# Attention 0 on 64-row tiles with two heads stacked in 128 partitions, cross attention 0's scores on 32-row tiles in a new order

### Which function is being tuned?

```python
x = x + attn0(layernorm(x))        # causal self-attention: 8 batches x 16 heads x 512x512 scores
    # logits = einsum('bqhd,bkhd->bhqk', q, k); upper triangle -inf; * 1/sqrt(16); softmax; @ v; @ out_w
x = x + xattn0(layernorm(x), ctx)  # cross attention on a context of 64 rows: scores = einsum('blhe,bshe->bhls', q, k), softmax, @ v, @ We
x = x + ffn0(layernorm(x))         # attention 1 (not causal), then a router, a dense MLP and 8 experts
...                                # layer 1: attention 2 (causal, with ALiBi), gated cross attention, SwiGLU
```

### Which lines change?

Attention 0 becomes "paired" as attention 1 is: two heads in 128 partitions, each score matmul on a tile of 64 rows, the even head into the first bank of a unit and the odd head into the second. Causal widths (128, 256, 384, 512) now pass through the paired path, and the rows of the maximum move from the stack to a matmul of their own. In cross attention 0 each float32 score matmul takes 32 rows (two heads) and 128 columns; two query tiles are scored in one step over four banks, one bank to each group of rows, and the plan of the steps is rewritten. The order of the MLP's opening steps changes too.

```diff
-                paired = not causal
+                paired = not alibi
...
                 def places(width, r):
                     per = 512 // width if width != 384 else 1
+                    if paired:
+                        return lambda i: (2 * r + i % 2, (i // 2) * width)
...
# exp, on TensorE: a matmul of keys and queries, then one of the maxima, for each head
                                 for i, j in enumerate(hs if paired else ()):
                                     rows = slice(64 * (j % 2), 64 * (j % 2) + 64)
-                                    nc.tensor.matmul(ps[:, 2 * bank + i, :], Ks[b % 2][rows, 2 * g + j // 2, kt * P:(kt + 1) * P],
-                                                     Qs[b % 2][rows, 2 * g + j // 2, :], start=True, stop=False)
+                                    k, o = at(i)
+                                    nc.tensor.matmul(ps[:, k, o:o + w], Ks[b % 2][rows, 2 * g + j // 2, kt * P:(kt + 1) * P],
+                                                     Qs[b % 2][rows, 2 * g + j // 2, q0[kt]:S], start=(o == 0), stop=False,
+                                                     skip_group_check=True)
...
-                                    last = nc.tensor.matmul(ps[:, 2 * bank + i, :], all_max[rows, :],
-                                                            max_rows[b % 2][rows, 2 * g + j // 2, :], start=False, stop=True)
+                                    last = nc.tensor.matmul(ps[:, k, o:o + w], all_max[rows, :],
+                                                            max_rows[b % 2][rows, 2 * g + j // 2, q0[kt]:S], start=False, stop=True,
+                                                            skip_group_check=True)
...
# max, on TensorE
+                                    last = nc.tensor.matmul(ps[:, k, o:o + w], Qs[b % 2][rows, 2 * g + j // 2, qt * P:(qt + 1) * P],
+                                                            Ks[b % 2][rows, 2 * g + j // 2, 0:w], start=(o == 0), stop=True,
+                                                            skip_group_check=True)
+                                for k in range(2 * bank, 2 * bank + 2) if causal and paired else ():
+                                    last = diagonal(k, len(hs) // 2 * w, w, w - P, mask_q)
...
# on VectorE, once in the stage's opening
-                                if paired and arg == (1, 1, QT - 1):
+                                if paired and arg == (1, int(norm_twice), QT - 1):
                                     nc.vector.memset(all_max[:], MAXS)
                                     for i in range(2):
                                         last = nc.vector.memset(max_rows[i][:], 0.0)
...
# cross attention 0: plan
-                    for n in range(4 * B + 10):
-                        b, t = n // 4, n % 4
-                        if b < B:
-                            step("scores", b, t, unit_no=n % 2)
...
+                    for b in range(B + 1):
+                        for t in (0, 2):
+                            n = 4 * b + t
+                            if n >= 3:
+                                side("turn", (n - 3) // 4, (n - 3) % 4)
+                            if b < B:
+                                step("scores", b, t)
+                            if t == 0 and b + 1 < B:
+                                side("rows", b + 1)
+                            if t == 2 and b:
+                                side("mix", b - 1)
+                            if 2 <= n < 4 * B + 2:
+                                side("turn", (n - 2) // 4, (n - 2) % 4)
+                            if b < B:
+                                step("exp", b, t)
...
+                            if b < B:
+                                step("exp", b, t + 1)
...
+                            if b < B:
+                                step("sums", b, t)
...
# cross attention 0: scores, on TensorE (G = 4 groups of 32 rows)
-                                take(u, C["shift_done"], n)
-                                for c in range(NC):
-                                    last = nc.tensor.matmul(unit(u)[:, c * J * SC:(c + 1) * J * SC],
-                                                            qT[b % 2][:, c, t * P:(t + 1) * P], Kd[b % 2][:, c, :],
-                                                            start=True, stop=True)
+                                take("scores", C["shift_done"], 2 * n)
+                                for i in range(2):
+                                    for c in range(NC):
+                                        for g in range(G):
+                                            rows, at = slice(32 * g, 32 * g + 32), (2 * i + c) * 2 * SC
+                                            last = nc.tensor.matmul(ps[:, g, at:at + 2 * SC],
+                                                                    qT[b % 2][rows, c, (t + i) * P:(t + i + 1) * P],
+                                                                    Kd[b % 2][rows, c, :], start=True, stop=True)
...
# the MLP's opening
-                front = [step for step in whole if step[0] in ("norm", "rows", "logits")]
+                front = [("norm", 0, None), ("rows", 0, 0), ("norm", 1, None), ("logits", 0, 0), ("rows", 1, 0), ("logits", 1, 0)]
...
# the columns of attention 0's query and key weights
-        "L0_attn_wqk": lay(heads_inner(i["L0_attn_qkv_w"][:, :2 * D])), "L0_attn_wv": lay(i["L0_attn_qkv_w"][:, 2 * D:]),
+        "L0_attn_wqk": lay(heads_paired(i["L0_attn_qkv_w"][:, :2 * D])), "L0_attn_wv": lay(i["L0_attn_qkv_w"][:, 2 * D:]),
```

More of the change, by code:

```diff
@@ L395, in places @@
                     per = 512 // width if width != 384 else 1
+                    if paired:
+                        return lambda i: (2 * r + i % 2, (i // 2) * width)
                     return lambda i: (2 * r + i // per, (i % per) * width)
                 def unit_view(r, n, width):
+                    if paired:
+                        return ps[:, 2 * r:2 * r + 2, 0:n // 2 * width].rearrange("p e (k w) -> p e k w", w=width)
                     if width == 384:
@@ L793, in _ @@
                                     rows = slice(64 * (j % 2), 64 * (j % 2) + 64)
-                                    last = nc.tensor.matmul(ps[:, 2 * bank + i, :], Qs[b % 2][rows, 2 * g + j // 2, qt * P:(qt + 1) * P],
-                                                            Ks[b % 2][rows, 2 * g + j // 2, :], start=True, stop=True)
+                                    k, o = at(i)
+                                    last = nc.tensor.matmul(ps[:, k, o:o + w], Qs[b % 2][rows, 2 * g + j // 2, qt * P:(qt + 1) * P],
[3 more added lines that the diff above has]
+                                    last = diagonal(k, len(hs) // 2 * w, w, w - P, mask_q)
                                 for i, j in enumerate(() if paired else hs):
@@ L880, in _ @@
                                 to = Pt[(b * 16 + g * 4 + kt + 1) % 3]
-                                nc.scalar.activation(to[:, hs[0]:hs[-1] + 1, 0:w], unit_view(bank, len(hs), w), ACT.Exp,
+                                heads = to[:, hs[0]:hs[-1] + 1, 0:w]
+                                if paired:
+                                    heads = heads.rearrange("p (k e) w -> p e k w", e=2)
+                                nc.scalar.activation(heads, unit_view(bank, len(hs), w), ACT.Exp,
                                                      scale=1.0 / math.sqrt(HD)).then_inc(A["exp_done"], 1)
@@ L1001, in _ @@
                                 if paired:
-                                    cols = Mx[g][:, 0:4 * QT].rearrange("p (e j t) -> p e j t", e=2, j=2)[:, :, hs[0] // 2, qt]
+                                    cols = Mx[g][:, 0:4 * QT].rearrange("p (e j t) -> p e j t", e=2, j=2)[
+                                        :, :, hs[0] // 2:hs[-1] // 2 + 1, qt]
                                 else:
@@ L1051, in cross_weights @@
         def cross_weights(wq_d, wk_d, wv_d, wo_d, kmask_d, bias):
-            NC, J = D // P, P // HD
+            NC = D // P
             tile = tiles_of(lanes[0])
-            w = {"wq": tile(DC, D), "wk": tile(DC, D), "wv": tile(DC, D), "wo": tile(NC, D), "kmask": tile(J * SC),
+            w = {"wq": tile(DC, D), "wk": tile(DC, D), "wv": tile(DC, D), "wo": tile(NC, D), "kmask": tile(2 * SC),
                  "bq": tile(NC), "bk": tile(NC), "bv": tile(D), "bo": tile(D), "ctx": tile(D)}
@@ L1067, in cross_attention @@
             NC = D // P
-            J = P // HD
+            G = P // 32
             HC = H // 2
@@ L1077, in cross_attention @@
                 ctxT = sb(st, tag + "ctxT", [P, DC, P])
-                Kd = [sb(st, f"{tag}Kd{i}", [P, NC, J * SC]) for i in range(2)]
+                Kd = [sb(st, f"{tag}Kd{i}", [P, NC, 2 * SC]) for i in range(2)]
                 Vd = [sb(st, f"{tag}Vd{i}", [P, HC, 2 * HD]) for i in range(2)]
@@ L1115, in plan @@
                     side("values", 0)
-                    for n in range(4 * B + 10):
```

(67 more changed lines are left out.)

1 line of the change is left out of this document (added).

### What did one profiled run look like?

How to read it: one execution, slowest core, us unless ns; L and a number is a source line. 1 busy time by engine, 2 the same in 40 slices (tenths; PEclk the granted TensorE clock), 3 DMA queues, 4 the chain that set the end, 5 groups by cost and what they waited for, 6 DMA issues and landing times. The chain is left out here.

```text
span 3006.3 us, 39221 instructions
## 1 busy us (share of the span) xinstructions
PE 2775.5 (92%) x15306; PEld 1624.4 (54%) x15306; DVE 1564.8 (52%) x2590; ACT 1098.0 (37%) x1439; POOL 618.6 (21%) x786
## 2 busy tenths in 40 slices
PE   6999998987899998699989999899999899999999
PEld 3444544553233322366668888445555567776555
DVE  4667775876788888433111111277776454452322
ACT  2444444542555655312112222144444434331110
POOL 1333434441123221100400000212110122220000
PEclk8899999999999999799999999989999999999999
DMA  6424421200011111210135555425343100000000
GB/s 88 51 36 55 68 30 38 59 18 29 29 52 52 60 37 37 66 56 14 56 110 184 185 184 189 61 37 68 40 68 42 45 3 23 12 0 8 14 14 21
DMA packets 150861, 168.27 MB, mean 56 GB/s; under 512 B 25692, under 2 KB 137692, under 8 KB 150684
## 3 DMA queue, kind: packets, MB, share of 16 engines
q1 hardware_dynamic: 145800, 151.79, 22.7%
q0 software_dynamic: 4912, 14.42, 1.5%
HBM read 85.93 MB, written 24.90 MB: 37 GB/s over the span
## 5 line engine op out<-in xcount | busy, mean ns | idle before, releaser
L1005 DVE TENSOR_REDUCE a1Mx<-ps 128x2 f32<-128x1024 f32 x256 | 306.4, 1211 | 47.4 <-PE ps L794 42.9
L881 ACT ACTIVATE a1Pt<-ps 128x1024 f32<-128x1024 f32 x256 | 256.6, 1022 | 161.3 <-PE ps L772 161.1
L1005 DVE TENSOR_REDUCE a0Mx<-ps 128x4 f32<-128x512 f32 (+2 forms) x192 | 197.5, 1039 | 90.9 <-PE ps L754 89.6
L1005 DVE TENSOR_REDUCE a2Mx<-ps 128x4 f32<-128x512 f32 (+2 forms) x192 | 197.3, 1040 | 71.8 <-PE ps L754 71.6
L840 PE MATMUL ps<-xnT,lane 128*128 128x512 f32 x384 | 194.5, 633 | 15.5 <-DVE a0parts L1026 4.9
L881 ACT ACTIVATE a0Pt<-ps 128x1024 f32<-128x1024 f32 (+1 forms) x192 | 164.0, 879 | 114.1 <-PE ps L777 112.7
L881 ACT ACTIVATE a2Pt<-ps 128x1024 f32<-128x1024 f32 (+1 forms) x192 | 164.1, 880 | 105.3 <-PE ps L754 105.3
L2399 ACT ACTIVATE e_hT<-ps,e_b 128x256 f32<-128x256 f32 x184 | 77.1, 470 | 290.1 <-PE ps L2362 290.1
L754 PE MATMUL ps<-mask_q,identb 128*128 128x128 bf16 (+2 forms) x704 | 177.2, 252 | 0.0
L2371 PE MATMUL ps<-e_w,e_hT 128*128 128x256 f32 x736 | 165.0, 382 | 11.7 <-ACT e_hT L2399 11.7
L2362 PE MATMUL ps<-e_xsT,e_w 128*128 128x256 f32 x736 | 164.4, 382 | 2.6 <-DMA e_w<-L_ffn_W 2.6
(11 more groups left out here) (326 smaller groups left out, 5035.0 us busy)
## 6 DMA issues: line engine op xcount, KB each, us to landing
e_w<-L_ffn_W SPq DMA_DIRECT2D x46, 1024.0 KB, 7.5
a0Q<-a0parts SPq DMA_DIRECT2D x64, 128.0 KB, 4.2
a0K<-a0parts SPq DMA_DIRECT2D x64, 128.0 KB, 5.8
a1Q<-a1parts SPq DMA_DIRECT2D x128, 64.0 KB, 2.6
a1K<-a1parts SPq DMA_DIRECT2D x128, 64.0 KB, 2.6
a2Q<-a2parts SPq DMA_DIRECT2D x64, 128.0 KB, 4.2
a2K<-a2parts SPq DMA_DIRECT2D x64, 128.0 KB, 5.7
sorted_rows<-x0zeros SPq DMA_DIRECT2D x8, 768.0 KB, 4.0
```

What stands on the lines that cost most here:

```text
L881: nc.scalar.activation(to[:, hs[0]:hs[-1] + 1, 0:w], unit_view(bank, len(hs), w), ACT.Exp, scale=1.0 / math.sqrt(HD)).then_inc(A["exp_done ...
L1005: nc.vector.reduce_max(cols, unit_view(bank, len(hs), w), AX.X).then_inc(A["max_done"], 1)
```

### How fast was the old version?

| what | value |
|---|---|
| median of 3 runs | 3004.82 us (3001.12 to 3008.43) |
| profiled execution, its own time | 3008.26 us |
| its span in the trace | 3006.3 us |
| TensorE (PE) busy | 2775.5 us, 92% |
| VectorE (DVE) busy | 1564.8 us, 52% |
| ScalarE (ACT) busy | 1098.0 us, 37% |
| GpSimd (POOL) busy | 618.6 us, 21% |
| mean granted clock of TensorE | 0.966 |

### What was predicted before the run?

TensorE was taken to bound both touched stages, attention 0 and cross attention 0. The terms 24 - 2 + 19 + 1 = 42 us gave 2963 us, range 2930 to 2989.

### What happened to the run time?

Run time stayed within half a per cent, up by 0.46%.

| | before | changed |
|---|---|---|
| median of 20 runs | 2997.89 us (2981.92 to 3008.43) | 3010.81 us (3004.51 to 3017.63) |
| ratio, 95% interval | | 1.0046 (1.0033 to 1.0058) |
| profiled execution, its span | 3006.3 us | 3011.8 us |
| PE busy | 2775.5 us | 2738.3 us |
| mean granted clock of TensorE | 0.966 | 0.962 |

The change makes the kernel slower by 0.46%, about 13 us.

What follows compares the result with a forecast made beforehand.

Steps and rivals of the forecast that it cites:

- the longer list of stack transfers: Attention 0's opening: the longer list, with the memsets, may cost 2 us.
- The 24 us from the pairing: Attention 0: pairing heads halves the max pass's streaming, saving about 0.75 us for each of 32 groups, nearly all on the path.
- The strongest way to slower: Four banks per score step serialise TensorE and VectorE in cross attention 0, clock falls further: about 3020 us; slower given 0.04.
- 19 us were forecast: Cross attention 0: gain counted with gaps left, from VectorE's 14% of some 200 us plus 7 us from narrower keys.
- Half of the 61 us of score matmuls: Cross attention 0: TensorE saving if four row tiles overlap, a quarter of streamed columns but four times the weight loads.
- VectorE was to become the limit: Cross attention 0: after TensorE's saving VectorE limits at 34.25 of 40 us, leaving 14% of some 200 us.
- 1 us forecast: The MLP's opening: the change there gives 1 us.

### Why was the prediction wrong?

The forecast was 2963 us, 42 us faster, in a range of 2930 to 2989 us, with a chance of 0.93 for faster. The kernel became 0.46% slower (3010.81 us against 2997.89 us).

**The failed step: the longer list of stack transfers was charged once, with 2 us in the opening.** It costs in every batch. Attention 0 copies queries and keys of the next batch by 32 transfers instead of 16, and one queue issues them at 0.66 us each, 21.4 us in a row. The rows of the score maxima are in the same queue behind them. The transpose that yields them came 14 us before they could be queued, and TensorE stood still 6 to 8 us in each of seven batches, 49.3 us in all against 3.8 us before. Behind each wait it ran at half clock for some us more. **This is the main cause, and three kernels show it.** With half of those transfers queued one group later, and nothing else different from the changed kernel, attention 0 was 62 us shorter and the kernel took 2944.3 us, 1.7% below the kernel before. With 32 transfers instead of 16 put into the kernel before, matmuls unpaired, it took 3054 us against 2997 us, and seven such waits appeared, 34.0 us in all. With attention 0 unpaired (one head to a matmul, 16 transfers) and the two other parts kept, it took 2963 us against 2994 us.

The 2 us put on the opening did not show there: attention 0's first turning of the maxima came at 53.2 us against 52.9 us.

The forecast had the means to see the failed step. The queue's timeline of the kernel before was not read: there 16 transfers take 10 to 12 us to issue, and a group of four heads lasts some 13 us, so that doubling them overruns the group. Waits for the maxima were already there, three of them, up to 2.3 us, though of another kind: the rows were queued in time and were 8 to 10 us in flight behind larger transfers. An earlier hint was that "DMA" stood as the releaser of the exp matmuls. The stage was called TensorE-bound by its busy share of 95%, which was true before and says nothing of how near the next limit is.

**The 24 us from the pairing: a second step that failed, for the saved streaming did not shorten the stage.** The forecast halved the streaming of the max pass (the scores with queries on partitions, for the row maxima) and put nearly all of it on the path. Two heads on 64 rows do go through in about the time of one: in attention 1 of the kernel before the next matmul starts 0.24 us after a pair. But with half of the transfers queued one group later in both kernels, a batch of attention 0 took 50.8 us paired and 51.0 us unpaired at full clock, 0.2 us less instead of 3 us: over four batches the score matmuls took 7.4 us less and all other matmuls 7.5 us more. The whole stage was 5 us shorter in the traces (382.1 against 387.3 us), and the kernel about 14 us faster in time (2944.3 against 2958.8 us; ratios to the kernel before 0.983 and 0.9877, whose intervals leave about 2 to 26 us). One thing that the sum left out is the change of tile size. Where the mask's matmul on all 128 rows follows a pair on 64 rows, its weight load is no longer hidden, and it starts about 0.1 us late; a unit of two heads of 512 columns saved 0.12 us instead of 0.22 us. The Trainium skill, page "TensorE: Matmul & The Clock Gate", section "The mechanism" of the part on packing, says that weight loads are pulled ahead of running matmuls where their row groups do not conflict or they go to the background weight buffer. The unpaired kernel agrees, with the mask's load at the start of the scores before it (194.12 us); behind a 64-row pair the load came 0.30 us after the pair's start (193.09 against 192.79 us). Why it was not pulled ahead there was not tried.

**The clock was not where it was feared, and mattered more.** The strongest way to slower was a falling clock and serialised engines in cross attention 0. That stage began at 0.87 (540 to 580 us), ran at 1.00 from 580 to 680 us and got faster. The price of that rival, about 3020 us, lies near the 3011 us measured, but by luck: what it describes did not happen. In attention 0 the clock followed the waits, not the thin matmuls: 1.00 from 100 to 400 us in both kernels with half of the transfers queued later, paired or not, 0.91 to 0.95 in the changed one. Short waits of the kernel before cost it too: behind the one of 2.33 us TensorE ran at 0.50 from 204 to 212 us, though behind those of 0.80 and 0.66 us it stayed at 1.00. Queueing half of the transfers later took 7 us off the unpaired stage against one trace of it (394.4 to 387.3 us) and 21 us against another (408.4 us); by the times, ratios of 0.9877 and 0.9907 to the kernel before, some 9 us with intervals that overlap.

**Cross attention 0: right in direction and size.** 19 us were forecast, and 25 us came (234.0 to 208.7 us in the traces). Four traces with the new order have 203.2 to 209.3 us, four with the old one 228.0 to 234.2 us. Half of the 61 us of score matmuls was to be saved; two thirds were, 19.7 us being left, so the four 32-row tiles did overlap. VectorE was to become the limit; it is now as busy as TensorE, 35.92 against 36.07 of 40 us, and which of them limits the stage was not tried.

**The MLP's opening: 1 us forecast, 7.6 us by the trace.** With the new order of its steps alone put into the kernel before, the opening was as short (35.8 us against 43.7 us), but the kernel took 2992.6 us against 2993.7 us, a ratio of 0.9993 (0.9972 to 1.0015), so how much of it reaches the end stays open.

### What carries over to other kernels?

When a change makes more and smaller transfers, count them in the queue's own timeline: number times issue time (mostly 0.63 us here, at times up to 1 us), against the time until the next urgent transfer behind them in the same queue. Before matmuls are made cheaper, look for the small waits on the engine that is to get faster, and for its time at half clock: moving 16 prefetches behind an urgent row took 62 us off a stage in which the cheaper matmuls saved 5 us. And price a smaller tile with its neighbours, by the time from batch to batch: here the other matmuls gave back what the paired ones saved.

### What did the runs show of the hardware?

- The same bytes can load the DMA engines very differently. A load of 512 KB queued behind them landed in 10.1 us in the kernel before and in 4.3 us behind the cut ones (medians). The kernel before issued 16 transfers of 128 KB from 128 partitions to 16 while the engines were busy at a share of 0.86, and 1.00 over the next 9.6 us. Cut into 32 of 64 KB from 64 partitions to 16, of even and odd heads, the share over the issue was 0.29, at 95 GB/s against 118 GB/s. Why the whole ones kept the engines so busy was not tried.
- Cut into 32 with 8 partitions on the receiving side, the same bytes moved at 64 GB/s over the issue, and TensorE went on 13 us after the small rows behind them were queued (238.66 to 251.65 us).
- A wait of TensorE of 2.3 us, with 8 us at half clock behind it, cost more in clock than in idleness. In the changed kernel each wait of 6 to 8 us was followed by some 3 us at 0.50. The same wait, of under 2 us near 82 us, was followed by 12 us at 0.50 in one trace of the same code and by 1.00 in another.
- Four float32 matmuls on 32-row tiles, with 128 columns of weights each, do overlap: 512 of them in the trace took 19.7 us, where 128 on all 128 rows with 512 columns each, as many columns in all, had taken 61.1 us.
